# The front in another order, with the rotation closed by VectorE

## What was changed

In TensorE's queue the transposes of XD move from behind the last feature group to behind the first, those of XN to behind the second, and both go through the banks of W, no longer those of G. ScalarE's copies of them follow, and its other copies are put in another order: q, k and v of block p ahead of the second normalisation, xn1T ahead of the middle parts, zT between them. VectorE closes each half of the rotation behind its own products, and masks the windows ahead of the moments of the outgoing rows. GpSimd no longer has the rotation, and adds the bias to X2 after the splitting.

```diff
@@ GpSimd, each round
-                if d is not None:
-                    for m in range(4):
-                        pool.wait_ge(S["c_drain"], d * NC + m // 2 * 2 + 2)
-                        G_.tensor_tensor(rc[:, m, :], rc[:, m, :], rs[:, m, :],
-                                         ALU.add if m % 2 else ALU.subtract).then_inc(S["rot_ready"], 1)
...
+                if a is not None:
...
+                    pool.wait_ge(S["x2_load"], 16 * (a + 1))
+                    if p is not None:
+                        pool.wait_ge(S["xd_ready"], p + 1)
+                    G_.tensor_tensor(X2[:], X2[:], bias0[:, 0, :].unsqueeze(1).to_broadcast([P, TPB, D]),
+                                     ALU.add).then_inc(S["xb_ready"], 1)
                 if p is not None and p + 1 < NB:
                     incoming(p + 1)
@@ ScalarE, each round
-                if a is not None:
-                    for g in range(4):
+                for g in range(4):
+                    if a is not None:
                         features(a, g)
-                    for k in range(DC):
-                        act.wait_ge(S["x_fill"], a * NX + k + 1)
-                        A.copy(xdT[:, k, :], G[:, k, :]).then_inc(S["x_drain"], 1)
-                if p is not None:
-                    for k in range(DC):
-                        act.wait_ge(S["p_fill"], p * NP_ + k + 1)
-                        A.copy(xnT[:, k, :], G[:, k, :]).then_inc(S["p_drain"], 1)
+                    if a is not None and g == 0:
+                        for k in range(DC):
+                            act.wait_ge(S["x_fill"], a * NX + k + 1)
+                            A.copy(xdT[:, k, :], W[:, k, :]).then_inc(S["x_drain"], 1)
+                    if p is not None and g == 1:
+                        for k in range(DC):
+                            act.wait_ge(S["p_fill"], p * NP_ + k + 1)
+                            A.copy(xnT[:, k, :], W[:, k, :]).then_inc(S["p_drain"], 1)
                 if d is not None:
                     at_least(act, S["store_p"], d * 96)
                     for m in range(4):
                         act.wait_ge(S["rot_ready"], d * 4 + m + 1)
                         A.copy(parts[:, 0, m, :], rc[:, m, :]).then_inc(S["hi_ready"], 1)
+                if p is not None:
+                    for m in range(2 * DC):
+                        act.wait_ge(S["p_fill"], p * NP_ + DC + m + 1)
+                        A.copy(qkT[:, m, :], G[:, m % 2, :]).then_inc(S["p_drain"], 1)
...
                 if b is not None:
...
-                if d is not None:
-                    for m in range(4):
-                        act.wait_ge(S["r1_ready"], d * 4 + m + 1)
-                        A.copy(parts[:, 1, m, :], rc[:, m, :]).then_inc(S["mid_ready"], 1)
                 if b is not None:
...
                         A.copy(xn1T[:, k, :], G[:, k, :]).then_inc(S["b_drain"], 1)
...
-                    for k in range(DC):
+                for m in range(4):
+                    if d is not None:
+                        act.wait_ge(S["r1_ready"], d * 4 + m + 1)
+                        A.copy(parts[:, 1, m, :], rc[:, m, :]).then_inc(S["mid_ready"], 1)
+                    if b is not None and m % 2:
+                        k = m // 2
                         act.wait_ge(S["b_fill"], b * NB_ + DC + k + 1)
                         A.activation(zT[:, k, :], G[:, k, :], ACT.Identity,
@@ VectorE
+            def rotate(d, n):
+
+                dve.wait_ge(S["turned"], d * 4 + 2 * n + 2)
+                dve.wait_ge(S["c_drain"], d * NC + 2 * n + 2)
+                for m in (2 * n, 2 * n + 1):
+                    V.tensor_tensor(rc[:, m, :], rc[:, m, :], rs[:, m, :],
+                                    ALU.add if m % 2 else ALU.subtract).then_inc(S["rot_ready"], 1)
...
                         turn(d, 2 * g)
                         turn(d, 2 * g + 1)
+                        rotate(d, g)
...
-                if b is not None:
-                    outgoing_moments(b)
                 if a is not None:
                     for h in range(H0):
                         mask(a, h)
+                if b is not None:
+                    outgoing_moments(b)
@@ TensorE
+            def turned_w(free, src, fill):
+
+                for k in range(DC):
+                    if free:
+                        at_least(pe, S[free[0]], free[1] + k + 1)
+                    transposes(W[:, k, :], src, k).then_inc(S[fill], 1)
...
+                w_free = ("w_drain", b * NW + W_OUT) if b is not None else None
                 if a is not None:
                     features(a, 0)
+                    pe.wait_ge(S["xd_ready"], a + 1)
+                    turned_w(w_free, XD, "x_fill")
+                    w_free = ("x_drain", a * NX)
...
                 if a is not None:
                     features(a, 1)
+                if p is not None:
+                    pe.wait_ge(S["xn_ready"], (p + 1) * TPB)
+                    turned_w(w_free, XN, "p_fill")
+                    w_free = ("p_drain", p * NP_)
...
                     features(a, 3)
-                    pe.wait_ge(S["xd_ready"], a + 1)
-                    turned(free, XD, "x_fill")
-                    free = ("x_drain", a * NX)
-                if p is not None:
-                    pe.wait_ge(S["xn_ready"], (p + 1) * TPB)
-                    turned(free, XN, "p_fill")
-                if a is not None:
+                    pe.wait_ge(S[w_free[0]], w_free[1] + DC)
                     for h in range(H0):
                         windows(a, h)
```

More of the change, by code:

```diff
@@ L114, in front @@
                  "xn_ready xd_ready feat xb_ready den_ready xn1_ready z_ready rot_ready hi_ready r1_ready mid_ready lo_ready "
-                 "wq_ready bias_ok store_t store_p store_v store_r store_x store_z spare")
+                 "wq_ready turned bias_ok store_t store_p store_v store_r store_x store_z spare")
         ident = sb("ident", [P, P])
@@ L329, in _ @@
                         G_.tensor_tensor(parts[:, 2, m, :], rc[:, m, :], parts[:, 1, m, :], ALU.subtract).then_inc(S["lo_ready"], 1)
+                if a is not None:
+                    if it == 1:
+                        pool.wait_ge(S["w_load"], 16 * LOADS_W)
+                        G_.tensor_tensor(bias0[:, 0, :], bias0[:, 0, :], bias0[:, 1, :], ALU.add).then_inc(S["bias_ok"], 1)
+                        pool.wait_ge(S["bias_ok"], 1)
+                    pool.wait_ge(S["x2_load"], 16 * (a + 1))
[3 more added lines that the diff above has]
+                                     ALU.add).then_inc(S["xb_ready"], 1)
                 if p is not None and p + 1 < NB:
@@ L361, in _ @@
                         A.copy(parts[:, 0, m, :], rc[:, m, :]).then_inc(S["hi_ready"], 1)
+                if p is not None:
+                    for m in range(2 * DC):
+                        act.wait_ge(S["p_fill"], p * NP_ + DC + m + 1)
+                        A.copy(qkT[:, m, :], G[:, m % 2, :]).then_inc(S["p_drain"], 1)
+                    for u in range(2):
+                        act.wait_ge(S["p_fill"], p * NP_ + 3 * DC + u + 1)
+                        A.copy(v0[:, p % 2, 2 * u:2 * u + 2, :].rearrange("p t c -> p (t c)"),
+                               G[:, u, :]).then_inc(S["p_drain"], 1)
                 if b is not None:
@@ L510, in turn @@
                 to = rs if odd else rc
-                V.scalar_tensor_tensor(to[:, 2 * n, :], bank, bqk[:, m:m + 1], tab[:, odd, :], ALU.add, ALU.mult)
+                V.scalar_tensor_tensor(to[:, 2 * n, :], bank, bqk[:, m:m + 1], tab[:, odd, :], ALU.add, ALU.mult).then_inc(S["turned"], 1)
                 V.scalar_tensor_tensor(to[:, 2 * n + 1, :], bank, bqk[:, m:m + 1], tab[:, 1 - odd, :],
                                        ALU.add, ALU.mult).then_inc(S["c_drain"], 1)
+            def rotate(d, n):
[4 more added lines that the diff above has]
+                                    ALU.add if m % 2 else ALU.subtract).then_inc(S["rot_ready"], 1)
             def values(d, u):
@@ L673, in _ @@
                             pe.wait_ge(S["p_drain"], p * NP_ + DC + m - 1)
+                        elif free:
+                            pe.wait_ge(S[free[0]], free[1] + m + 1)
                         columns(G[:, m % 2, :], wqkv, m * P, xnT, "p_fill")
```

## What the kernel has to compute

```python
x = L0_attn_x                                     # [1, 4096, 256] float32
xn = _layernorm(x)
x = x + _L0_attn_ref(xn, ...) + _L0_ffn_ref(xn, ...)   # linear attention in windows of 32; FP6-quantised product
xn = _layernorm(x)
x = x + _L1_attn_ref(xn, ...) + _L1_ffn_ref(xn, ...)   # softmax attention, 16 heads, rotary; MoE, top 2 of 8

# in _L0_attn_ref (8 heads of 32, 128 features):
qp = jax.nn.elu(einsum('bhcsd,hdf->bhcsf', q, proj)) + 1.0     # kp likewise from k
kv = einsum('bhcsf,bhcsd->bhcfd', kp, v)
num = einsum('bhcsf,bhcfd->bhcsd', qp, kv)
out = num / (einsum('bhcsf,bhcf->bhcs', qp, kp.sum(axis=3)) + 1e-08)
# in _L0_ffn_ref: xd, wd = x and weight, quantised to an FP6 grid in blocks of 32 and scaled back
out = xd @ wd.T + bias
# in _L1_attn_ref: x_norm = layer_norm(x, g1, beta1), q and k from it, then
rot = jnp.stack([t0 * cos - t1 * sin, t0 * sin + t1 * cos], axis=-1)
```

## Baseline

| what | value |
|---|---|
| time, median of 3 | 4616.81 us (4616.56 to 4619.07) |
| the profiled execution: its own time, its span | 4626.26 us, 4624.5 us |
| busy over the whole span: TensorE, VectorE, ScalarE, GpSimd | 91%, 71%, 58%, 9% |
| of the 40 us from 360 to 400 us, busy TensorE, VectorE, ScalarE, GpSimd | 33.89, 31.81, 20.70, 14.63 us |
| mean granted TensorE clock in those 40 us, of full speed | 0.91 |
| GpSimd, the rotation's closing adds and subtracts (L298), all of them | 57.7 us in 32 operations |

### One profiled run, no edit

One profiled execution on the slowest core, in us unless ns is written; L12 is line 12 of the kernel. 1 busy time (PEld: TensorE's weight loads), 2 busy tenths in 40 slices (PEclk: granted clock), 3 DMA queues, 4 the chain that ended last, 5 costly groups with the idle time before them and its releaser, 6 DMA issues. The chain is left out here.

```text
span 4624.5 us, 70156 instructions
## 1 busy us (share of the span) xinstructions
PE 4221.0 (91%) x23643; PEld 1849.4 (40%) x23944; DVE 3267.1 (71%) x5315; ACT 2670.8 (58%) x5129; POOL 409.1 (9%) x370
## 2 busy tenths in 40 slices
PE   6888725999999999999999999999998899999999
PEld 3665501222222222222222222222223788876666
DVE  6877557999999999999999999999990011112111
ACT  4445302777777777777777777777776222222222
POOL 1233464000000000000000000000000100011110
PEclk8989856999999999999999999999999999999999
DMA  4222356000001200001300000000002755531111
GB/s 144 74 92 78 105 115 157 12 3 4 3 3 24 55 2 4 2 3 22 57 3 4 2 3 4 2 3 4 3 3 92 244 192 191 191 121 61 53 51 37
DMA packets 216336, 256.22 MB, mean 55 GB/s; under 512 B 39408, under 2 KB 187120, under 8 KB 214416
## 3 DMA queue, kind: packets, MB, share of 16 engines
q1 hardware_dynamic: 206064, 221.64, 16.6%
q0 software_dynamic: 9888, 30.04, 2.1%
HBM read 180.57 MB, written 70.78 MB: 54 GB/s over the span
## 5 line engine op out<-in xcount | busy, mean ns | idle before, releaser
L1199 DVE TENSOR_REDUCE a_MX<-a_MP 128x1 f32<-128x512 f32 x4096 | 2631.5, 685 | 144.9 <-PE a_MP L1073 84.2
L1171 ACT ACTIVATE a_PT<-a_ST 128x512 f32<-128x512 f32 x4096 | 2108.4, 605 | 810.4 <-PE a_ST L1092 519.3
L1106 PE MATMUL a_OT<-a_PT,a_VG 128*32 128x512 f32 x8192 | 1093.9, 606 | 1.2 <-ACT a_PT L1171 0.9
L1092 PE MATMUL a_ST<-a_QS,a_KS 128*128 128x512 bf16 x3795 | 1033.4, 383 | 56.9 <-ACT a_PT L1171 23.6
L1073 PE MATMUL a_MP<-a_KS,a_QS 64*128 64x512 bf16 x4096 | 817.0, 396 | 153.8 <-DVE a_MX L1199 105.7
L1073 PEld LDWEIGHTS a_MP<-a_KS,a_QS 64*128 64x128 bf16 x4096 | 196.9, 93 | 1403.3 <-DVE a_MX L1199 1341.0
L1092 PEld LDWEIGHTS a_ST<-a_QS,a_KS 128*128 128x128 bf16 x4096 | 319.9, 98 | 551.4 <-ACT a_PT L1171 279.3
L1398 ACT ACTIVATE e_hT<-e_up,e_BF 128x256 f32<-128x256 f32 x312 | 147.9, 474 | 411.8 <-PE e_up L1351 411.7
L1351 PE MATMUL e_up<-e_xT,e_WF 128*128 128x256 f32 x1248 | 323.9, 383 | 0.8 <-DVE e_xT L1408 0.8
L1360 PE MATMUL e_dn<-e_WP,e_hT 128*128 128x256 f32 x1248 | 321.9, 381 | 0.0
L1106 PEld LDWEIGHTS a_OT<-a_PT,a_VG 128*32 128x32 f32 x8192 | 161.4, 108 | 235.9 <-ACT a_PT L1171 215.9
(11 more groups left out here) (220 smaller groups left out, 2820.8 us busy)
## 6 DMA issues: line engine op xcount, KB each, us to landing
e_WF<-Wfc SPq DMA_DIRECT2D x39, 1024.0 KB, 5.0
e_WP<-Wproj SPq DMA_DIRECT2D x39, 1024.0 KB, 7.1
a_QS<-scr_qparts SPq DMA_DIRECT2D x384, 32.0 KB, 7.4
a_KS<-scr_kparts SPq DMA_DIRECT2D x48, 256.0 KB, 11.8
scr_xs<-f_zero SPq DMA_DIRECT2D x1, 9984.0 KB, 33.0
e_XS<-scr_xs SPq DMA_DIRECT2D x39, 256.0 KB, 2.7
scr_ys<-e_Y SPq DMA_DIRECT2D x39, 256.0 KB, 2.1
f_X<-x SPq DMA_DIRECT2D x16, 512.0 KB, 4.6
```

The source lines that it names most:

```text
L1092: T.matmul(ST[:, c % SBANKS, :], KS[j][:, h, u * P:(u + 1) * P], QS[j][:, bass.ds((b * HG + h) * BLK, BLK)], start=True, stop=True).then_i ...
L1106: last = T.matmul(OT[w, :], VG[j][:, u, w], PT[:, (HG * u + h) % RING, :], start=u == 0, stop=u == KT - 1)
L1171: nc.scalar.activation(PT[:, c % RING, :], ST[:, c % SBANKS, :], ACT.Exp, scale=SOFT_SCALE).then_inc(S["exp_done"], 1)
L1199: V.reduce_max(MX[:, side, x:x + 1], bank(e + side), AX.X).then_inc(S["mp_free"], 1)
```

## Measured

Change in run time: -0.72%.

The changed kernel takes 4583.99 us (4578.43 to 4589.73, 4 executions), the kernel before, on the same chip, 4617.75 us (4616.56 to 4619.07): 0.9928 of it, with a 95% interval of 0.9912 to 0.9944. That is 33.8 us less. The profiled executions differ by more than the first series does, because the one of before took 4626.26 us and the one of after 4579.57 us; so where the gain lies is read from the two traces, and how large it is from the series.

The account below looks back on a forecast made before the run. TensorE, the front's longest chain, was taken as the bound; 1.1 + 3.7 + 1.1 + 1.8 + about 1.5 less 3.0 gave 6.2 us a full round. Five full rounds' 31 us plus 9 from partial ones gave 4577 us, range 4555 to 4604.

Parts of the forecast that it names:

- TensorE is the longest chain, and what counts is its stalls: In a full front round of 68.29 us, TensorE works nearly without break except stalls of 2.42, 3.69 and 3.13 us.
- the rival: Front: VectorE becomes the longest chain, its added 2.8 us in each of eight blocks paid in full, 4639 us; slower 0.05.
- The stall of 3.69 us ahead of the transposes of XN goes, and one of about 3 us comes ahead of the masks: Front: transposes between feature groups remove the second stall, gaining 3.7 us; windows waiting for masks cost 3.0 us.
- The sum: Gain per full front round: 1.1 + 3.7 + 1.1 + 1.8, about 1.5 from smaller gaps, less 3.0, gives 6.2 us.
- The stall ahead of the products for v shrinks to 1.3 us, and 1.8 us of slow products come back: Front's first stall, 2.42 us waiting for VectorE, shrinks to about 1.3, gaining 1.1 us; faster products behind it gain 1.8.
- The rotation on GpSimd stretches VectorE's products: Front features: three VectorE products took 4.03 us beside two GpSimd operations; the plain price of one is 0.69 us.
- The stall ahead of Z shrinks from 3.13 to about 2 us: 1.1 us: Front's third stall, waiting for copies of xn1T behind the middle parts, shrinks because xn1T is copied first; gain 1.1 us.
- the first stall: TensorE's 2.42 us stall in a front round, waiting for VectorE, whose feature products share the time with GpSimd's rotation.
- About 1.5 us from smaller gaps at the features and the rotation's products: Front: smaller gaps of TensorE at features and turns give about 1.5 us a full round.
- 6.2 us a full round, 1.5 us a partial one, 40 us in all: Front: five full rounds give 31 us, six partial rounds at about 1.5 each 9 more, total about 40 us.

## Review

### Why the prediction was right in time, and wrong on where it came from

The main cause of the measured gain is ScalarE's order at the end of the round: xn1T is copied ahead of the middle parts, no longer behind them. Put alone into the kernel before, this one reordering gave a ratio of 0.9909 (0.9892 to 0.9926), as much as the whole change (0.9928 in one series, 0.9913 in the other). Taken alone out of the changed kernel, it left a ratio of 0.9958, about half the gain. The traces agree: of the 38.7 us that the five full rounds of the changed kernel lost, 21.3 us lie between the transposes of XN1, the second layer's normalised rows, and the next round, which is where the reordering acts. The other 17.4 us lie ahead of it; with the reordering alone only 4.1 us did, so most of them are the other parts' work. Which part's is not shown: the rotation's move won 5.9 us alone, and the transposes were only tried by taking them out.

How it works is in the rows. Before, the copies of xn1T stood behind four copies of the middle parts in ScalarE's queue. ScalarE's timeline in one round of the kernel before:

```profile
399.93 0.69 ACT L384 ACTIVATE f_rden<-f_F,f_tiny 128x512 f32<-128x512 f32 x1 [1.06 <-PE f_F L603]
400.51 1.76 ACT L388 CAST f_parts<-f_rc 128x512 bf16<-128x512 f32 x3
402.77 0.62 ACT L388 CAST f_parts<-f_rc 128x512 bf16<-128x512 f32 x1 [0.49 <-POOL f_rc L326]
403.29 1.06 ACT L393 COPY f_xn1T<-f_G 128x512 f32<-128x512 f32 x2
```

and with the reordering alone:

```profile
317.14 0.69 ACT L384 ACTIVATE f_rden<-f_F,f_tiny 128x512 f32<-128x512 f32 x1 [1.06 <-PE f_F L604]
317.75 1.08 ACT L389 COPY f_xn1T<-f_G 128x512 f32<-128x512 f32 x2
318.71 1.15 ACT L395 CAST f_parts<-f_rc 128x512 bf16<-128x512 f32 x2
```

The middle parts held the copies of xn1T back by 2.8 us (400.51 to 403.29), mostly by their own length: only 0.49 us of it was a wait for GpSimd. TensorE idled 3.13 us ahead of the transposes of Z. What followed ran at 1.2 GHz: transposes of Z 1.94 us, router's product 3.42 us, product of XD 5.75 us. With xn1T first, in the old kernel, the idle time was 0.39 us and the same three took 1.06, 1.85 and 3.70 us. From the transposes of XN1 to the next round, 18.4 us became 11.2 us (12.9 us in one of the five full rounds); over the whole round TensorE's granted clock rose from 0.88 to 0.97. The Trainium skill's page "TensorE: Matmul & The Clock Gate", section "Part 1: The HAM clock gate", says that the clock is binary, half rate after idle and full rate once busy; the durations agree, 3.42 us beside 1.85 us for the same sixteen products.

Point by point:

- *TensorE is the longest chain, and what counts is its stalls.* Right as to the chain; the clock behind the stalls counted as much as they did. VectorE had 50.5 us of work in a round of 68.3 us and 47.2 and 49.5 us in two of 59.8 us; the rival, in which VectorE becomes the chain and the kernel ends at 4639 us, did not happen.
- *The stall of 3.69 us ahead of the transposes of XN goes, and one of about 3 us comes ahead of the masks.* Both happened: the first is gone, the new one is 3.49 us. The move of the transposes, the part of the change that looks largest, thus won 0.2 us of idle time at this point, and the clock gave less: the transposes of XN came down from 1.90 to 1.09 us, but the windows, now cut in two by the new stall, took 10.6 us (2.05 and 8.54 us) for 8.6 us before, and 9.5 us in the round before that one. The sum had no term for them. The move is not worthless in the new order: with the transposes alone put back the kernel took 4602.83 us, 19.0 us more.
- *The stall ahead of the products for v shrinks to 1.3 us, and 1.8 us of slow products come back.* Measured 1.6 us in three of the full rounds and 0.8 us in two, and 5.41 us became 3.72 us, so 1.7 us.
- *The rotation on GpSimd stretches VectorE's products.* Right, and removed: the longest of 128 took 1762 ns before and 693 ns after. The Trainium skill's page "GPSIMD Engine Reference", section "Specifications", says that GpSimd's SBUF interfaces are shared with VectorE, with contention where VectorE's instruction has two SBUF inputs; these have two, and the trace agrees. But the move alone, in the old order, gave only a ratio of 0.9989, since a stall of 1.02 us ahead of the transposes of XD and slower windows took most of it back. Put back on GpSimd alone in the new order it cost 11.6 us.
- *The stall ahead of Z shrinks from 3.13 to about 2 us: 1.1 us.* This is the step that failed. The stall fell to 1.44 us, so by 1.7 us, and the sum had no term at all for the clock behind it. The prediction counted slow products behind the first stall, and named the transposes of Z at 1.94 us, but did not see that they, the router's product and the product of XD were slow for the same reason. From the transposes of XN1 to the next round, 18.4 us became 13.3 us in two of the full rounds and 14.4 us in three, where the product of XD was still slow (5.38 us): 4.3 us on average, where the sum had 1.1 us.
- *About 1.5 us from smaller gaps at the features and the rotation's products.* Before there were 0.51 and 0.91 us of them in a round, and they went. New ones took 0.4 to 1.0 us back: 0.39 us ahead of the product of XD in each full round and, in four of the five, 0.27 us ahead of the attention's output product or 0.63 us ahead of the transposes of XD.
- *6.2 us a full round, 1.5 us a partial one, 40 us in all.* Measured in the traces: 7.7 us (38.7 us in five rounds) and 1.1 us (6.7 us in the rest). The time fell 33.8 us in the first series and 42.7 us in the second. 4577 us were forecast and 4583.99 us measured, inside the range. That it came so close is in part luck, since two errors met: ahead of the transposes of XN1 the sum had 5.1 us a full round and the traces show 3.5, behind them it had 1.1 us and the traces show 4.3. In the traces the front lost 45.4 us, more than forecast; the first series shows less because the executions of before in it (4616.56 to 4619.07 us) were 7 to 10 us shorter than the profiled one.

The parts do not add. The reordering alone won 41.3 us; the changed kernel, which has it and five other parts, won 33.8 and 42.7 us. With the reordering alone the last three full rounds took 58.0 us, after two of 61.1 and 62.0 us; in the changed kernel the last three took 59.8 us, after two of 58.3 and 58.6 us, and the sums of the five differ by 1.0 us. The end of the round is longer in the changed kernel, 13.3 to 14.4 us against 11.2 us, with 1.44 us ahead of Z instead of 0.39 us: the copies of q, k and v now come ahead of the second normalisation, which therefore sits directly ahead of the denominators and xn1T. That it is this move is argued from ScalarE's rows, where the normalised Z ends just as the first denominator starts, and not shown by a run. What stays open: the kernel with the transposes put back also has the reordering, and yet takes 0.9946, not 0.9909. The remaining differences, the rotation on VectorE, the masks ahead of the moments, the place of the q, k and v copies and GpSimd's later bias, were not tried one by one on top of the reordering, and the transposes were not moved alone in the old kernel.

### What to carry to other kernels

Price a stall of TensorE by what follows it as well as by its length: set the duration of each product behind it beside that of the same product elsewhere, and put the difference in the sum. Look for the copy that TensorE waits for and for what stands ahead of it in its engine's queue; work there that TensorE does not need soon is the first thing to move. When a change has several parts, try the smallest alone: here each of three parts taken out of the whole cost something, 11.6 us for the rotation, 19.0 us for the transposes and about half of the gain for the order of the copies, and only putting one in alone showed that it was enough. Compare all rounds and not one: the same stretch took 13.3 us in some rounds of one execution and 14.4 us in others.

### What the runs showed of the hardware that was not expected

- Where the clock falls is not settled by the stall right ahead. An idle time of 2.42 us ahead of the products for v was followed by 5.41 us for them in the kernel before, and one of 2.41 us ahead of the same products by 3.72 us in a round of the kernel with the reordering alone. With the middle parts first, an idle time of 3.52 us was followed by transposes of 1.94 us in one round and of 1.06 us in the next, and there the router's product was slow, 3.13 us for 1.85.
- VectorE and GpSimd shared the same work in more than one way. Two of GpSimd's operations beside four of VectorE's products took 3.32 us while the four products took 4.63 us in some rounds of a kernel, and 4.52 us while the products took 3.4 us in others, in the kernel before and with the reordering alone. The stall of TensorE behind it was 2.4 us in the first case and 1.34 us in the second.
- Executions of one kernel spread by some 11 us in a series and more between series: 4578.43 to 4589.73 us for the changed kernel in one series, 4614.38 to 4630.87 us for the kernel before over the three. Of two profiled executions of the changed kernel, round 3 took 58.29 us in one and 59.77 us in the other (its windows behind the stall 5.94 and 7.41 us), and the spans are 4577.8 and 4581.8 us; what differed in the others is not shown.
